# Tiles of a fused graph layer and expert layer begin after two scattered chunks, with the fourth chunk and the graph's preparation inside tiles 0 to 7

## What was changed

Two chunks (of 16 and 23 nodes) are waited for ahead of the first tile instead of three (16, 18 and 17), and a first table covers tiles 0 to 11, a second one tiles 12 to 23; both are made in the opening. Of the third chunk, now 12 nodes, three are scattered ahead of the tiles and nine in tiles 0 to 4. The routing of the fourth chunk, the graph's layer norm, the normalised adjacency and their writes to DRAM move into tiles 0 to 7. The quads start at tile 8 instead of tile 0, and what follows them (the sums, the later chunks, their scatters) is placed later by 5 to 8 tiles. Buffers `xnt`, `xsplit` and `xT` move to other storage (left out below).

```diff
 HC = H // 128
 PAIRS = E * (E - 1) // 2
 CH = 28
-CHUNKS = [(25, 16), (41, 18), (59, 17), (76, 24), (100, 28), (15, 10), (0, 15)]
...
+CHUNKS = [(25, 16), (41, 23), (64, 12), (76, 24), (100, 28), (15, 10), (0, 15)]
+WIDTH = [18, 24, 18, 24, 28, 18, 18]
 NC = len(CHUNKS)
 EARLYC = 4
...
 GATE = 3
...
+START = 2
...
 XG_PARTS = sum(len(r) for r in GROUPS)
-STAGES = [(2, 0, 24), (3, 24, 48), (4, 48, 72), (5, 72, PHASE), (NC - 1, PHASE, TILES + AHEAD)]
-ROUTE = {4: 4, 5: 22}
-END = 44
-SUM_AT = {19: 0, 27: 1, 31: 2, 35: 3, 40: 4}
-NODES_AT = {7 + k: range(76 + 2 * k, 78 + 2 * k) for k in range(12)}
-NODES_AT.update({29 + k: range(100 + 7 * k // 3, 100 + 7 * (k + 1) // 3) for k in range(12)})
-NODES_AT.update({43 + k: range(15 + k, 16 + k) for k in range(10)})
-NODES_AT.update({END + 14 + k: range(3 * k // 4, 3 * (k + 1) // 4) for k in range(20)})
-SELF = [*range(29, 43)]
+STAGES = [(1, 0, 12), (2, 12, 24), (3, 24, 48), (4, 48, 72), (5, 72, PHASE), (NC - 1, PHASE, TILES + AHEAD)]
+LATE = 8
+ROUTE = {4: 8, 5: 22 + LATE}
+END = 44 + LATE
+SUM_AT = {19 + LATE: 0, 27 + LATE: 1, 31 + LATE: 2, 35 + LATE: 3, 40 + LATE: 4}
+SOON = 3
+NODES_AT = {k: range(64 + SOON + 2 * k, min(66 + SOON + 2 * k, 76)) for k in range(5)}
+NODES_AT.update({8 + k: range(76 + 9 * k // 4, min(76 + 9 * (k + 1) // 4, 100)) for k in range(11)})
+NODES_AT.update({34 + k: range(100 + 7 * k // 3, 100 + 7 * (k + 1) // 3) for k in range(12)})
+NODES_AT.update({49 + k: range(15 + 2 * k // 3, 15 + 2 * (k + 1) // 3) for k in range(15)})
+NODES_AT.update({64 + k: range(k, k + 1) for k in range(15)})
+SELF = [*range(65, 79, 2)]
 PADS_AT = (13, 15, 17, 21)
-TABLE_AT = {1: 3, 2: 14}
-RANKS_AT = {3: 1, 4: 12, 5: 17}
+TABLE_AT = {2: 0, 3: 13}
+RANKS_AT = {4: 11, 5: 17}
 UNITS = 2 * RING
 SLOTS = 6
-FEW, MANY = STAGES[0][2], TILES - PHASE
...
                 first_weights(t)
-            sp.wait_ge(xn_done, 1)
-            for g in range(5):
-                write_x(g)
-            sp.wait_ge(nt_done, 1)
-            for g in range(5):
-                write_nt(g)
-            for c in range(GATE):
+            for c in range(START):
                 sp.wait_ge(rows_out[c], 16 * CHUNKS[c][1])
...
             for t in range(PHASE):
-                if t % 2 == 0 and 1 <= t // 2 - 1 and t // 2 < NQ:
-                    load_pack(t // 2)
-                if t % 2 == 1 and 0 <= t // 2 - 3 < NQ:
-                    store_go(t // 2 - 3)
+                quad = (t - LATE) // 2
+                if t % 2 == 0 and 2 <= quad < NQ:
+                    load_pack(quad)
+                if t % 2 == 1 and 0 <= quad - 3 < NQ:
+                    store_go(quad - 3)
...
+                if t == 4:
+                    sp.wait_ge(xn_done, 1)
+                    for g in range(5):
+                        write_x(g)
+                if t == 5:
+                    sp.wait_ge(nt_done, 1)
+                    for g in range(5):
+                        write_nt(g)
+                if t == 8:
                     sp.wait_ge(xg_out, 16 * XG_PARTS)
                     sp.wait_ge(nt_out, 16 * 5)
                     load_pack(0)
                     load_pack(1)
+                    load_chunk(4)
                 if t >= SLOTS // 2:
                     if t >= SLOTS:
...
-                for n in range(first, first + count):
+                for n in range(first, first + (count if c < START else SOON)):
                     scatter_node(c, n)
...
-            for c in range(GATE):
-                pool.wait_ge(rows_out[c], 16 * CHUNKS[c][1])
+            pool.wait_ge(w2_low, E)
...
                 prepare(t, 0, None)
             for t in range(PHASE):
-                if t == 1:
+                if t == LATE:
...
             nc.scalar.activation(gln[:, 1, :], gln[:, 0, :], ACT.Sqrt, bias=epsc[:, :]).then_inc(groot_ready, 1)
-            act.wait_ge(norm_ready, 1)
-            for j in range(NG):
-                last = nc.scalar.activation(xn[:, j * D:(j + 1) * D], pay[:, j, 0:D], ACT.Identity, bias=gln[:, 5, j:j + 1],
-                                            scale=gln[:, 2, j:j + 1])
-            last.then_inc(xn_done, 1)
             act.wait_ge(deg_ready, 1)
             nc.scalar.activation(deg[:, 3, :], deg[:, 2, :], ACT.Sqrt).then_inc(groot_ready, 1)
-            roots(3)
-            start(3)
-            chunk_fours(3)
             act.wait_ge(in_gw, 16 * 5)
-            first, count = CHUNKS[EARLYC]
-            act.wait_ge(xg_out, 16 * XG_PARTS)
-            act.dma_start(pay[:, first:first + count, 0:D], x[:, first:first + count, :]).then_inc(in_chunk[EARLYC], 16)
+
+            def graph_rows(a, b):
+                act.wait_ge(norm_ready, 1)
+                for j in range(a, b):
+                    last = nc.scalar.activation(xn[:, j * D:(j + 1) * D], pay[:, j, 0:D], ACT.Identity, bias=gln[:, 5, j:j + 1],
+                                                scale=gln[:, 2, j:j + 1])
+                if b == NG:
+                    last.then_inc(xn_done, 1)
 
             def take_x(s, n):
...
 
             def before(u):
-                if u % 4 == 2 and u // 4 < NQ:
-                    take_z(u // 4)
-                if u % 4 == 3 and u // 4 < NQ:
-                    relu_h(u // 4)
-                if u % 4 == 0 and 0 <= u // 4 - 2 < NQ:
-                    post(u // 4 - 2)
+                k = u // 4 - LATE // 2
+                if u % 4 == 2 and 0 <= k < NQ:
+                    take_z(k)
+                if u % 4 == 3 and 0 <= k < NQ:
+                    relu_h(k)
+                if u % 4 == 0 and 0 <= k - 2 < NQ:
+                    post(k - 2)
+                if u < 5:
+                    graph_rows(5 * u, 5 * u + 5)
+                c = EARLYC - 1
+                if u == 2:
+                    roots(c)
+                if 0 <= u - 5 < LAST4[c] - FIRST4[c]:
+                    take_yT(FIRST4[c] + u - 5)
+                if 0 <= u - 4 < LAST4[c] - FIRST4[c]:
+                    normalise(FIRST4[c] + u - 4)
+                if u == 14:
+                    gap_exp(c)
                 r = u - 2 * END
                 if r == 3:
                     roots(NC - 1)
...
-            fours(range(FIRST4[3], FIRST4[3] + 2))
-            fours(range(FIRST4[3] + 2, LAST4[3]))
...
             def beside(u):
-                k = u // 4
+                k = u // 4 - LATE // 2
+                c = EARLYC - 1
+                if 0 <= u - 4 < LAST4[c] - FIRST4[c]:
+                    transposes(FIRST4[c] + u - 4)
+                if 0 <= u - 5 < LAST4[c] - FIRST4[c]:
+                    logits(FIRST4[c] + u - 5)
+                if u == 14:
+                    pe.wait_ge(logits_taken, EARLYC)
+                    ranks(c)
...
+                if u % 4 == 1 and 0 <= k < NQ:
                     z(k)
...
             pe.sem_inc(e_ready, 5)
-            for c in range(GATE):
+            for c in range(START):
                 pe.wait_ge(rows_out[c], 16 * CHUNKS[c][1])
...
             pe.wait_ge(rank_taken, GATE)
-            pe.wait_ge(logits_taken, EARLYC)
-            pe.wait_ge(table_ready, 1)
+            pe.wait_ge(logits_taken, GATE)
+            pe.wait_ge(table_ready, 2)
...
+            count_tiles(0)
+            low(3)
+            mix_for(5)
+            spread(0)
+            low(4)
+            mix_for(6)
+            write_steps(0)
             top1(2)
             choice(2, 1)
-            low(3)
-            mix_for(5)
             pair(2)
-            low(4)
-            mix_for(6)
+            low(5)
+            mix_for(7)
             weights(2)
             place(2)
-            low(5)
-            mix_for(7)
+            low(6)
+            count_tiles(1)
+            low(7)
             graph_stats()
-            low(6)
-            count_tiles(0)
-            low(7)
+            spread(1)
+            graph_degrees()
+            write_steps(1)
             graph_norm()
-            spread(0)
-            graph_degrees()
-            write_steps(0)
-            stats(3, 0, CHUNKS[3][1])
-            graph_adj()
-            factors(3)
-            row_factors(3)
-            fusion_weights()
-            blocks(0)
-            add_bias(3)
-            blocks(1)
...
             def beside(u):
-                k = u // 4
-                if u % 4 == 3 and 1 <= k and k + 1 < NQ:
+                k = u // 4 - LATE // 2
+                if u % 4 == 3 and 0 <= k + 1 < NQ:
                     blocks(k + 1)
...
+                c = EARLYC - 1
+                if u == 0:
+                    stats(c, 0, CHUNKS[c][1] // 2)
+                if u == 1:
+                    stats(c, CHUNKS[c][1] // 2, CHUNKS[c][1])
                 if u == 2:
-                    choice(EARLYC - 1, 0)
+                    graph_adj()
                 if u == 3:
-                    choice(EARLYC - 1, 1)
+                    factors(c)
+                    row_factors(c)
                 if u == 5:
-                    pair(EARLYC - 1)
+                    fusion_weights()
```

(90 more changed lines are left out.)

## The program it belongs to

```python
# x, adj: (128, 128, 128)
def gnn(x, adj):                         # GROUPS: 25, 9, 7, 6 and 6 of the first 25 nodes
    for g, idx in enumerate(GROUPS):
        h = graph_conv(x[:, idx], adj[:, idx][:, :, idx], W1[g], b1[g])     # 128 -> 256
        out = graph_conv(h, adj_g, W2[g], b2[g])                            # 256 -> 128
        fused[:, idx] += softmax(fusion_w)[g] * out
# graph_conv: relu(norm_adj @ (x @ W) + b), norm_adj = dinv * (adj + I) * dinv
def ffn(x):                              # tokens N = 16384, D 128, H 512, 8 experts, top 2
    logits = x @ Wr + br
    top_p, top_idx = top_k(softmax(logits), 2); weights = top_p / sum(top_p)
    xe = layernorm(x) * ln_g[e] + ln_b[e]
    y[e] = gelu(xe @ W1[e] + b1[e], approximate=False) @ W2[e] + b2[e]
    return sum over the two experts of weights * y
x = x + gnn(layernorm(x), adj)
x = x + ffn(layernorm(x))
```

## The kernel as it stood

| | before |
|---|---|
| median of 3 runs | 737.52 us (736.49 to 738.22) |
| profiled execution, own time | 737.1 us |
| its span in the trace | 735.4 us |
| TensorE (PE) busy | 642.7 us, 87% |
| VectorE (DVE) busy | 571.8 us, 78% |
| ScalarE (ACT) busy | 521.0 us, 71% |
| GpSimd (POOL) busy | 417.7 us, 57% |
| chain that ended last | PE 67%, DVE 13%, POOL 8%, issue 5%, DMA 3% |

### Profiler output for the unedited kernel

The page is one execution under the profiler, slowest core; times in us unless marked ns, Lnnn a source line. Parts: engine busy times, 40 slices in busy tenths (PEclk is TensorE's granted clock), DMA queues, the critical chain, the costliest instruction groups (busy, mean ns, idle before and its releaser), DMA issues.

```text
span 735.4 us, 27134 instructions
## 1 busy us (share of the span) xinstructions
PE 642.7 (87%) x9273; PEld 603.9 (82%) x9273; DVE 571.8 (78%) x1792; ACT 521.0 (71%) x1076; POOL 417.7 (57%) x515
## 2 busy tenths in 40 slices
PE   1858432898999998999979899999999999999994
PEld 1635132788999997998969899999999999999994
DVE  5697960799866689879978999888887787778774
ACT  3863562767566666657767868888888888888883
POOL 4177761035756423477778668886755554564562
PEclk9977557899999999999999999999999999999997
DMA  9994498655576964886876756896844444645320
GB/s 264 259 233 181 153 337 247 216 154 169 148 183 199 170 152 122 227 204 171 236 178 215 213 168 180 288 358 227 320 131 122 123 138 131 215 138 158 102 88 15
DMA packets 107370, 138.52 MB, mean 188 GB/s; under 512 B 26320, under 2 KB 82648, under 8 KB 107024
## 3 DMA queue, kind: packets, MB, share of 16 engines
q1 hardware_dynamic: 88896, 114.18, 52.5%
q0 software_dynamic: 16000, 21.33, 10.9%
q10 hardware_dynamic: 2384, 1.86, 1.1%
HBM read 206.52 MB, written 32.75 MB: 325 GB/s over the span
## 4 chain that ended last, share of the span: by engine, by line
PE 67%; DVE 13%; POOL 8%; issue 5%; DMA 3%; ACT 1%; SPq 1%; POOLq 0%; DVEq 0%; ACTq 0%
PE bank L1163 9%; PE bank L1162 8%; PE bank L1164 8%; PE bank L1178 8%; PE bank L1179 8%; PE bank L1177 8%; POOL pay_rows L627 7%; PE bank L995 4%; PE bank L983 3%; DVE split_w L1658 2%; PE bank L1072 2%; PE bank L1173 2%; DVE stat L1288 2%; PE bank L1006 1%; PE bank L970 1%
## 5 line engine op out<-in xcount | busy, mean ns | idle before, releaser
L666 POOL DMA_INDIRECT out<-pay x156 | 175.2, 1123 | 186.0 <-DVE pay L1653 107.8
L847 ACT ACTIVATE pay<-bank 128x512 f32<-128x512 f32 x312 | 187.4, 601 | 109.0 <-PE bank L1164 105.2
L1658 DVE SCALAR_TENSOR_TENSOR split_w<-pay,split_w 128x512 f16<-128x512 f32 x312 | 215.3, 696 | 55.2 <-ACT split_w L852 53.9
L852 ACT ACTIVATE split_w<-pay 128x512 f16<-128x512 f32 x312 | 194.5, 624 | 0.0
L627 POOL DMA_INDIRECT pay_rows<-pay,slot x128 | 134.4, 1050 | 44.3 <-issue 36.0
L1162 PE MATMUL bank<-pay,stage 128*128 128x128 f16 x728 | 134.0, 220 | 1.2 <-DVE split_w L1658 1.2
L1163 PE MATMUL bank<-pay,stage 128*128 128x128 f16 x728 | 134.3, 222 | 0.0
L1164 PE MATMUL bank<-pay,stage 128*128 128x128 f16 x728 | 133.5, 219 | 0.0
L1178 PE MATMUL bank<-stage,split_w 128*128 128x128 f16 x728 | 131.8, 220 | 0.0
L1179 PE MATMUL bank<-stage,split_w 128*128 128x128 f16 x728 | 131.8, 220 | 0.0
L1177 PE MATMUL bank<-stage,split_w 128*128 128x128 f16 x728 | 131.7, 219 | 0.0
(11 more groups left out here) (227 smaller groups left out, 1651.4 us busy)
## 6 DMA issues: line engine op xcount, KB each, us to landing
stage<-w_blocks SPq DMA_DIRECT2D x182, 544.0 KB
split_w<-w_blocks SPq DMA_DIRECT2D x130, 544.0 KB
pay<-pay_rows SPq DMA_DIRECT2D x158, 66.5 KB
w_blocks<-split_w SPq DMA_DIRECT2D x8, 512.0 KB
out<-pay POOLq DMA_INDIRECT x156
stage<-in_L_ffn_W SPq DMA_DIRECT2D x1, 2048.0 KB
stage<-in_L_ffn_W SPq DMA_DIRECT2D x4, 512.0 KB, 10.6
pay_rows<-pay,slot POOLq DMA_INDIRECT x128, 3.4
```

The lines of the kernel that those rows point to most:

```text
L666: nc.gpsimd.indirect_dma_start(out=out_rows, out_offset=bass.IndirectOffsetOnAxis(ap=prow[s][:, TOKEN:TOKEN + 1].bitcast(I32), axis=0), in ...
L847: nc.scalar.activation(hid[v % 4], hid_bank[v % 3][:, :], ACT.Gelu, scale=1.0 / S4096).then_inc(gelu_ready, 1)
L852: nc.scalar.activation(hh[v % 4], hid[v % 4], ACT.Copy, scale=S64).then_inc(high_ready, 1)
L1658: V.scalar_tensor_tensor(out=hl[v % 4], in0=hid[v % 4], scalar=S64, in1=hh[v % 4], op0=ALU.mult, op1=ALU.subtract).then_inc(split_ready, 1)
```

## Timing with the edit

The edit cost 2.9% of the run time.

The changed kernel is slower: 758.51 us median of 4 runs (755.51 to 760.67) against 737.00 us for the kernel before in the same series. The ratio is 1.0288, 95% interval 1.0249 to 1.0327. The prediction was 734.5 us, range 725 to 745 us, so it missed in size and in sign.

A forecast was written before the change was run, and what follows sets the result against it. TensorE was taken to bound the tiles, GpSimd's scatters the opening; 23 us earlier start, less 9 us TensorE work and 18 us idle TensorE, plus about 7 us refilled, is 3 us saved: 734.5 us, range 725 to 745 us.

The forecast's parts named there:

- The start: Opening: twelve fewer scatters ahead of the first row load and no packs; first layer near 108 us, 23 us earlier.
- Tiles 0 to 7: Moved-in ScalarE work, about 27 us, makes these tiles about 51 us, TensorE idle some 18; TensorE takes on about 9 us.
- plus about 7 us of idle time that shifted quads and fewer self-prepared rows on VectorE can fill later: Later tiles: moved quads and fewer rows prepared by VectorE itself fill idle time, winning back about 7 us.
- The strongest way to the other side: Graph writes between tile 4 and 5 weight loads, chunk 4's last scatter near tile 46: 5 us stalls each, about 744 us.

## Review

### Why the prediction was wrong

The prediction's sum was: start 23 us earlier, less 27 us for the work that tiles 0 to 7 take in (9 us of TensorE work and 18 us of its idle time), plus about 7 us of idle time that later quads and relieved engines would fill, so 3 us saved. Measured, the start is 20.1 us earlier, and from there on 39.3 us are lost.

**The start: right in kind, 3 us too much.** Waiting for 39 scatters ahead of the tiles instead of 51 did take the scatters off the opening's path, and the first quad's packs no longer hold VectorE. But the path then ran by the split weights, written by 94.6 us, and by SyncE's table reads and weight loads, so tile 0 began at 110.4 us instead of 130.5.

**Tiles 0 to 7: right.** 51 us were forecast with TensorE idle for 18 of them; 51.0 were measured with TensorE idle for 17.8, and ScalarE was busy 46.41. Eight bare tiles are 23.4 us (72 tiles from tile 84 on took 210.2 us before, 2.92 us each), so the work moved in costs 27.6 us, against the forecast's 27. With both parts, the graph rows and the fourth chunk up to its logits, put back in the opening the eight tiles took 28.1 us and the kernel 752.23 us; with the graph rows alone put back (and SyncE's writes moved later) 43.7 us and 753.70 us. So with both parts back the tiles win 22.9 us, but the first of them starts 17.8 us later. ScalarE's switches between Sqrt, Exp and Gelu are part of the 27.6 us. The Trainium skill's "ScalarE: Activation LUTs", section "What ACT_TABLE_LOAD costs", gives about 1283 ns for a load, and the trace agrees with 1.28 us; the page adds about 1380 ns of drain, but here the sqrt starts at 121.03 us, right behind a load that began at 119.74, so the measured cost of a switch is the load alone.

**The step that failed: "plus about 7 us of idle time that shifted quads and fewer self-prepared rows on VectorE can fill later".** The term was forecast as +7 us and measured as about -12 us: 27.6 us of the 39.3 us are the moved work, and 11.7 us more were lost where 7 us were to be won. By stretch: the quads that left tiles 0 to 7 had cost 16.7 us there (40.1 less 23.4), and tiles 36 to 47 took 23.7 us more, 7.0 over that price; tiles 48 to 155 took 9.6 us more; tiles 8 to 35 took 4.9 us less, all that came of the hoped-for 7. Idle time on TensorE was counted as if it could be filled by anything moved there. The step also took GpSimd's and SyncE's order as moving along with the quads, and one end of it did not.

**The main cause of the measured outcome.** Two losses together outweigh an opening 20.1 us shorter. One is the work moved into tiles 0 to 7: they take 51.0 us, with routing and graph rows but without quads, where they took 40.1 us with quads. The larger one is tiles 36 to 47, 73.5 us instead of 49.8. The change puts four of the quads there (TensorE is busy 66.42 us instead of 44.23), takes the preparation of rows in them from VectorE to GpSimd, and the routing of the fifth chunk ends 23.6 us later (slots at 326.25 us instead of 302.68), while tile 48 still is the first that waits for all 28 of its scatters. The quads on TensorE and GpSimd's queue are near each other in length there. With the four quads cut to a quarter it took 70.3 us, with GpSimd relieved of the rows' preparation 69.4 us, with both 69.0 us. With both eased tiles 36 to 43 sped up from 49.1 to 38.3 us and tile 46 then took 15.8 us, because the last scatter starts at 389.37 us, hardly earlier than the 392.07 us of the changed kernel, and SyncE waited 25.1 us for it (20.2 us in the changed kernel, 5.3 us before). So GpSimd's chain from the slots to the last scatter is shown to be a floor under the stretch. That the later slots put it there is read from the timelines: in the changed kernel and its nine edits tile 48 starts 72.4 to 77.7 us behind the slots, with slots anywhere from 320.5 to 340.2 us, but no run moved the slots against the tiles around them, or the boundary of tile 48.

**The strongest way to the other side was named, but too small.** The prediction gave it 744 us: writes between weight loads and the fifth chunk's last scatter one tile ahead of its deadline, 5 us each. The writes cost 1.8 us (moved later, tiles 0 to 7 took 49.2 us). The deadline was the right place, but it was priced as one wait at tile 46 and not as a queue that starts 23.6 us later. Spreading the same scatters over ten tiles instead of twelve removed the wait at tile 46 and lengthened tiles 36 to 43 by 5.3 us; the total was 757.16 us.

**Still open.** Tiles 48 to 155 lost 9.6 us, which is as much a part of the failed step as tiles 36 to 47 are. 9.2 of them lie in tiles 52 to 83, where more of the last chunk's routing now stands, as it begins eight tiles later: TensorE is busy 104.16 us there instead of 97.64, and VectorE 97.19 instead of 88.63. No run took it apart, nor the 2.3 us behind the last tile. What holds tiles 0 to 7 at 43.7 us once the graph rows are out is not settled either.

### What to carry to other kernels

When a block of side work is moved along a static order, list the points that do not move with it, here the tile at which a table admits a chunk's rows, and count the slack to each from the producer's end, not in places of the order but in the time of the engine that feeds it. A stretch with two limits of nearly equal length does not get shorter when one is eased, so before putting a price on "idle" time of the busiest engine, add up the queue of every other engine in the same stretch. Work beside a wait in the opening can be nearly free: with the graph rows there and SyncE's writes moved later the first tile started at 111.5 us, as with the writes moved alone, and tiles 0 to 7 were 5.5 us shorter. With the fourth chunk's routing there as well it was not: the start moved by 17.8 us for 22.9 us won in the tiles.

### What the hardware showed

- Back to back, GpSimd's scatters of 128 rows start mostly 1.27 us apart (389.16 and 390.43 us), at times 1.64 us (the next at 392.07). Between tiles, with the output rows, the preparation and three sums in the same queue, 28 of them took 65.8 us from the slots to the start of the last one, and 68.4 us in the kernel before.
- TensorE's granted clock was 0.50, the 1.2 GHz level, from 80 to 100 us in two runs with the graph rows in the opening, with TensorE busy 9.47 of the 20 us in both. The first tile started at 117.4 us in one and at 111.5 in the other, so the clock of that stretch does not explain the start.
